# Second halves of attention products added by DMA engines, in an attention and routed-FFN layer

### What does this kernel compute?

```python
q = rope(x @ Wq + bq); k, v = split((x @ Wdown + bdown) @ Wup + bup)   # 16 heads of 16; the "time" axis has length H
att = softmax(einsum('bthd,btgd->bthg', q, k) / sqrt(16))
x = layernorm(x + einsum('bthg,btgd->bthd', att, v).reshape(B, T, 256) @ Wout + bout)
scores = x @ w_router                          # per token; the top 512 of each 1024 go through the FFN
update = sigmoid(top) * (gelu(x[top] @ W1 + b1) @ W2 + b2)
x = layernorm(x with update added to the chosen tokens)
```

### What does the change do?

The 16 features of a query-key product are stored as two halves of 8 in two buffers. A DMA that GpSimd issues adds the second half buffer (128 x 2048 float32, 1 MB) to the first, and VectorE sums 8 features instead of 16. In the same way a DMA adds the second 8 keys of the products with values to the first 8, and TensorE adds up 8 keys (16 transposes) instead of 16 (32). The stages from the softmax on lie one iteration later, those from the sum of values on lie two later; buffers are added for it (three first halves, two second halves, two for the products with values), and room for them comes from sharing other tiles. VectorE takes 4 to 8 heads of the query-key products.

```diff
-    RANK = TB - 1 + 7
+    SOFT, VALUES, SUMS, OUT, NORM, COMPARE, COUNT = 3, 4, 5, 6, 7, 8, 9
+    RANK = TB - 1 + COUNT
...
-        return H - max(0, min(moves, 4) - 1) - len(due_batch("route", i - 1))
+        return max(H - 8, H - 4 - 3 * moves // 2 - len(due_batch("route", i - 1)))
...
-        qk_prod = sb("qk_prod", [P, 2, H * H * DH])
+        QP = H * H * DH // 2
+        qk_prod = sb("qk_prod", [P, 3 + 2, QP])
...
-        pv_prod = sb("pv_prod", [P, H * H * DH])
+        pv_prod = sb("pv_prod", [P, 2, H * H * DH])
...
+        def first_half(T):
+            return T % 3
+
+        def second_half(T):
+            return 3 + T % 2
+
         def products(T, h0, h1):
-            return qk_prod[:, T % 2, h0 * H * DH:h1 * H * DH].rearrange("p (h g d) -> p h g d", h=h1 - h0, g=H)
+            first, second = first_half(T), second_half(T)
+            ap = qk_prod[:, first:second + 1:second - first, h0 * H * DH // 2:h1 * H * DH // 2]
+            return ap.rearrange("p c (h g d) -> p h g c d", h=h1 - h0, g=H)
...
             def sum_values(T):
                 wait(pe, oT_copied, T)
-                for g in range(H):
-                    if g % HALF == 0:
-                        pe.wait_ge(pv_ready, 2 * T + g // HALF + 1)
+                pe.wait_ge(pv_added[T % 2], 16 * (T // 2 + 1))
+                for g in range(HALF):
...
             for i in range(LASTS):
+                T = tile(i, 2)
+                if T is not None:
+                    pool.wait_ge(qk_pool, T + 1)
+                    pool.wait_ge(qk_dve, shares(T + 1))
+                    pool.dma_start(qk_prod[:, first_half(T), :], qk_prod[:, second_half(T), :], accum_op=ALU.add
+                                   ).then_inc(qk_added[T % 2], 16)
                 T = tile(i, 1)
                 if T is not None:
                     hp = pool_heads(i)
                     pool.wait_ge(q_copied, T + 1)
                     pool.wait_ge(kv_copied, T + 1)
-                    wait(pool, logits_ready, T - 1)
+                    wait(pool, logits_ready, T - 2)
+                    wait(pool, qk_added[T % 2], 16 * (T // 2))
...
+                T = tile(i, VALUES)
+                if T is not None:
+                    pool.wait_ge(pv_ready, 2 * (T + 1))
+                    pool.dma_start(pv_prod[:, T % 2, 0:HALF * D], pv_prod[:, T % 2, HALF * D:], accum_op=ALU.add
+                                   ).then_inc(pv_added[T % 2], 16)
...
-                    dve.wait_ge(qk_pool, R_ + 1)
-                    dve.wait_ge(qk_dve, shares(R_ + 1))
-                    dve.tensor_reduce(logits[:, R_ % 2, :], qk_prod[:, R_ % 2, :].rearrange("p (n d) -> p n d", d=DH),
+                    dve.wait_ge(qk_added[R_ % 2], 16 * (R_ // 2 + 1))
+                    dve.tensor_reduce(logits[:, R_ % 2, :],
+                                      qk_prod[:, first_half(R_), :].rearrange("p (n d) -> p n d", d=DH // 2),
                                       AX.X, ALU.add).then_inc(logits_ready, 1)
```

More of the change, by code:

```diff
@@ L31, in build_layer @@
     E, QE = D + 1, D + 2
-    XR, YR, QR, VR, OR = 8, 16, 7, 4, 3
+    XR, YR, QR, VR, OR = 8, 16, 8, 5, 3
     SCALE = float(DH) ** -0.5
     HALF = H // 2
-    RANK = TB - 1 + 7
+    SOFT, VALUES, SUMS, OUT, NORM, COMPARE, COUNT = 3, 4, 5, 6, 7, 8, 9
+    RANK = TB - 1 + COUNT
     SCORE, YSCALE, OSCALE, TOKEN = range(D, D + 4)
@@ L119, in build_layer @@
         b1_sb = sb("b1_sb", [P, FT])
-        router_sb = sb("router_sb", [P, D])
-        router_junk = sb("router_junk", [P, D])
         router_mean = sb("router_mean", [P, 1])
@@ L127, in build_layer @@
         BW, BF, NB, BP = QE, 2 * QE, 3 * QE, 65
-        bias_sb = sb("bias_sb", [BP, QE])
-        bias_less = sb("bias_less", [BP, QE])
-        bias_rest = sb("bias_rest", [BP, QE])
         bias_cut = sb("bias_cut", [BP, 3, QE], BF16)
@@ L169, in build_layer @@
         score_row = sb("score_row", [P, S])
-        beats = sb("beats", [P, 2, S], BF16)
+        beats = sb("beats", [P, S], BF16)
         above = sb("above", [P, 2, TB])
@@ L179, in build_layer @@
         hidT = sb("hidT", [P, FT, K])
+        router_sb, router_junk = hidT[:, 4, 0:D], hidT[:, 4, D:K]
+        bias_sb, bias_less, bias_rest = hidT[0:BP, 5, 0:QE], hidT[0:BP, 6, 0:QE], hidT[0:BP, 7, 0:QE]
         gate_exp = sb("gate_exp", [P, KS])
@@ L182, in build_layer @@
         warm_sb = sb("warm_sb", [P, KS])
-        plus_sb = sb("plus_sb", [P, KS, D])
         out_sb = sb("out_sb", [P, OR, D])
@@ L202, in q_share @@
         def q_share(i):
-            return psD[:, 256:416] if i < 3 else psD[:, 404:500]
+            return psD[:, 256:416] if i < 3 else psD[:, 0:P]
         down_loaded, bdown_loaded, bias_loaded = sem("down_loaded"), sem("bdown_loaded"), sem("bias_loaded")
@@ L216, in build_layer @@
         out_stored = [sem(f"out_stored{n}") for n in range(OR)]
+        qk_added = [sem(f"qk_added{n}") for n in range(2)]
+        pv_added = [sem(f"pv_added{n}") for n in range(2)]
         pool_cleared, consts_ready, dve_consts = sem("pool_cleared"), sem("consts_ready"), sem("dve_consts")
@@ L228, in build_layer @@
                                                         sem("probs_ready"))
-        pv_ready, oT_half, oT_made, oT_copied = sem("pv_ready"), sem("oT_half"), sem("oT_made"), sem("oT_copied")
+        pv_ready, oT_made, oT_copied = sem("pv_ready"), sem("oT_made"), sem("oT_copied")
         attn_made, resid_ready = sem("attn_made"), sem("resid_ready")
@@ L253, in heads @@
         def heads(ap, h0, h1):
-            return ap.rearrange("p (h d) -> p h d", d=DH).unsqueeze(2).broadcast_to([P, h1 - h0, H, DH])
+            return ap.rearrange("p (h c d) -> p h c d", c=2, d=DH // 2).unsqueeze(2).broadcast_to(
+                [P, h1 - h0, H, 2, DH // 2])
         def keys(T, h0, h1):
             ap = kv_sb[:, T % VR, :].rearrange("p (g e) -> p g e", g=H)[:, :, 0:DH]
-            return ap.unsqueeze(1).broadcast_to([P, h1 - h0, H, DH])
+            return ap.rearrange("p g (c d) -> p g c d", c=2).unsqueeze(1).broadcast_to([P, h1 - h0, H, 2, DH // 2])
+        def first_half(T):
+            return T % 3
+        def second_half(T):
+            return 3 + T % 2
         def products(T, h0, h1):
-            return qk_prod[:, T % 2, h0 * H * DH:h1 * H * DH].rearrange("p (h g d) -> p h g d", h=h1 - h0, g=H)
+            first, second = first_half(T), second_half(T)
+            ap = qk_prod[:, first:second + 1:second - first, h0 * H * DH // 2:h1 * H * DH // 2]
+            return ap.rearrange("p c (h g d) -> p h g c d", h=h1 - h0, g=H)
         block = ctx.enter_context(nc.Block(no_gpsimd_drain=True))
@@ L276, in _ @@
             sp.dma_start(bdown_sb[:], bdown).then_inc(bdown_loaded, 16)
-            for T in range(1, 4):
+            for T in range(1, 2):
                 load_xT(T)
@@ L286, in _ @@
             for i in range(LASTS):
-                T = tile(i, -4)
+                T = tile(i, -2)
                 if T is not None:
                     load_xT(T)
-                T = tile(i, 7)
+                T = tile(i, COUNT)
                 if T is not None:
@@ L295, in _ @@
                     sp.wait_ge(scattered[b % 2], 16 * TB * (b // 2 + 1))
-                    wait(sp, plus_ready, KS * (b - 1))
+                    for s in range(KS):
+                        wait(sp, put_done[s], 16 * (b - 1))
                     wait(sp, targeted, b - 1)
@@ L336, in project_values @@
                 pe.wait_ge(lat_copied, T + 1)
-                wait(pe, row_copied, T - 6 + 1)
+                wait(pe, row_copied, T - COMPARE + 1)
                 pe.matmul(psKV[:], latT_sb[:], wup_sb[:], start=True, stop=True).then_inc(kv_made, 1)
@@ L353, in turn_score @@
             def turn_score(i):
-                T = tile(i, 6)
+                T = tile(i, COMPARE)
                 if T is not None:
@@ L421, in sum_values @@
                 wait(pe, oT_copied, T)
-                for g in range(H):
-                    if g % HALF == 0:
-                        pe.wait_ge(pv_ready, 2 * T + g // HALF + 1)
+                pe.wait_ge(pv_added[T % 2], 16 * (T // 2 + 1))
+                for g in range(HALF):
                     for a in range(KD):
-                        mm = pe.matmul(psO[:, a * P:(a + 1) * P], pv_prod[:, g * D + a * P:g * D + (a + 1) * P],
-                                       ident[:], start=(g == 0 and a == 0), stop=(g == H - 1), is_transpose=True,
+                        mm = pe.matmul(psO[:, a * P:(a + 1) * P], pv_prod[:, T % 2, g * D + a * P:g * D + (a + 1) * P],
+                                       ident[:], start=(g == 0 and a == 0), stop=(g == HALF - 1), is_transpose=True,
                                        skip_group_check=True)
-                    if g == HALF - 1:
-                        mm.then_inc(oT_half, 1)
                 mm.then_inc(oT_made, 1)
             def count_beats(i):
-                T = tile(i, 7)
+                T = tile(i, COUNT)
                 if T is not None:
```

(68 more changed lines are left out.)

### Where does the old version spend its time?

One profiled execution on the slowest core, in us unless ns is written; L12 is line 12 of the kernel. 1 busy time (PEld: TensorE's weight loads), 2 busy tenths in 40 slices (PEclk: granted clock), 3 DMA queues, 4 the chain that ended last, 5 costly groups with the idle time before them and its releaser, 6 DMA issues.

```text
span 829.2 us, 15225 instructions
## 1 busy us (share of the span) xinstructions
PE 750.1 (90%) x4567; PEld 594.9 (72%) x4567; DVE 735.6 (89%) x744; ACT 631.1 (76%) x2909; POOL 691.3 (83%) x361
## 2 busy tenths in 40 slices
PE   8778778777899999999999999999999999999997
PEld 4567767666667887678677887678677877678565
DVE  5999999999999999999999999999999999976101
ACT  2678887766987789877997789877997789867343
POOL 3669888989988999999999999999999999984524
PEclk9999998999999999999999999999999999999999
DMA  2300000010101111111111110111111110002200
GB/s 67 128 13 20 26 26 27 27 38 27 53 27 33 39 46 34 45 39 37 49 33 45 39 49 31 46 39 35 51 33 45 40 53 21 33 26 65 78 19 32
DMA packets 30327, 33.46 MB, mean 40 GB/s; under 512 B 4837, under 2 KB 27487, under 8 KB 30246
## 3 DMA queue, kind: packets, MB, share of 16 engines
q1 hardware_dynamic: 24872, 23.22, 9.1%
q0 software_dynamic: 4608, 8.48, 3.0%
q10 hardware_dynamic: 766, 0.79, 0.3%
HBM read 15.61 MB, written 21.10 MB: 44 GB/s over the span
## 4 chain that ended last, share of the span: by engine, by line
POOL 37%; PE 18%; DVE 11%; issue 10%; ACT 4%; POOLq 0%; DVEq 0%; ACTq 0%
POOL qk_prod L712 28%; DVE logits L866 6%; PE psF L400 6%; PE psF L416 5%; PE psO L426 3%; POOL chosen_dram L742 3%; DVE pv_prod L886 2%; POOL row_sb L718 2%; POOL out L769 2%; ACT expo L538 2%; PE psW L350 1%; POOL row_sb L721 1%; PE psQ L330 1%; PE psKV L338 1%; POOL rstd L761 1%
## 5 line engine op out<-in xcount | busy, mean ns | idle before, releaser
L712 POOL TENSOR_TENSOR qk_prod<-q_sb,kv_sb 128x3840 f32<-128x3840 f32 (+3 forms) x64 | 505.8, 7903 | 25.6 <-ACT kv_sb L565 24.6
L538 ACT ACTIVATE expo<-logits,neg_max 128x16 f32<-128x16 f32 x1024 | 299.4, 297 | 41.7 <-DVE neg_max L869 41.3
L426 PE MATMUL psO<-ident,pv_prod 128*128 128x128 f32 x2048 | 254.4, 284 | 41.0 <-DVE pv_prod L886 40.9
L886 DVE TENSOR_TENSOR pv_prod<-psD,kv_sb 128x2048 f32<-128x2048 f32 x128 | 287.3, 2286 | 2.2
L866 DVE TENSOR_REDUCE logits<-qk_prod 128x256 f32<-128x4096 f32 x64 | 282.6, 4416 | 7.2 <-issue 4.8
L426 PEld LDWEIGHTS psO<-ident,pv_prod 128*128 128x128 f32 x2048 | 238.8, 147 | 56.1 <-issue 47.8
L538 ACT ACTIVATION_READ_ACCUMULATOR expo<-logits,neg_max 128x1 f32 x1024 | 195.0, 190 | 0.0
L416 PE MATMUL psF<-w_sb,hidT 128*128 128x256 f32 x512 | 117.1, 383 | 0.0
L400 PE MATMUL psF<-chosenT,w_sb 128*128 128x512 f32 x256 | 116.1, 598 | 0.5 <-ACT hidT L502 0.5
L416 PEld LDWEIGHTS psF<-w_sb,hidT 128*128 128x128 f32 x512 | 95.9, 192 | 16.0 <-issue 0.7
L742 POOL DMA_INDIRECT chosen_dram<-row_sb,route x64 | 65.0, 1016 | 25.7 <-issue 11.3
(11 more groups left out here) (125 smaller groups left out, 841.6 us busy)
## 6 DMA issues: line engine op xcount, KB each, us to landing
xT_sb<-xT SPq DMA_DIRECT2D x64, 128.0 KB, 2.1
out<-out_sb SPq DMA_DIRECT2D x64, 128.0 KB, 2.0
chosen_x<-chosen_dram SPq DMA_DIRECT2D x32, 130.0 KB, 2.2
w_sb<-W SPq DMA_DIRECT2D x2, 1024.0 KB, 6.2
chosen_dram<-row_sb,route POOLq DMA_INDIRECT x64, 2.4
out<-plus_sb,target POOLq DMA_INDIRECT x32, 2.5
wq_sb<-Wq ACTq DMA_DIRECT2D x1, 257.0 KB, 3.3
wout_sb<-Wout ACTq DMA_DIRECT2D x1, 256.0 KB, 4.4
```

The costliest lines, as they stand in the source:

```text
L426: mm = pe.matmul(psO[:, a * P:(a + 1) * P], pv_prod[:, g * D + a * P:g * D + (a + 1) * P], ident[:], start=(g == 0 and a == 0), stop=(g == ...
L538: e = nc.scalar.activation(expo[:, u, h * H:(h + 1) * H], logits[:, u, h * H:(h + 1) * H], ACT.Exp, bias=neg_max[:, u, h:h + 1], accum_out ...
L712: pool.tensor_tensor(products(T, 0, hp), heads(q_sb[:, T % QR, 0:hp * DH], 0, hp), keys(T, 0, hp), ALU.mult).then_inc(qk_pool, 1)
L886: dve.tensor_tensor(pv_prod[:, g0 * D:g1 * D].rearrange("p (g h d) -> p g h d", g=HALF, h=H), weight[:, g0:g1, :].unsqueeze(3).broadcast_t ...
```

### How fast was the old version?

| | before |
|---|---|
| median of three runs | 831.06 us |
| the profiled execution, its time / its span | 831.0 us / 829.2 us |
| busy: TensorE, VectorE, ScalarE, GpSimd | 750.1, 735.6, 631.1, 691.3 us |
| mean granted TensorE clock | 0.977 |
| chain that ended last, by engine | GpSimd 37%, TensorE 18%, VectorE 11%, issue 10%, ScalarE 4% |
| DMA moved | 33.46 MB, mean 40 GB/s |

### Faster or slower?

The kernel now needs 11.1% more time.

The kernel after takes 923.76 us against 830.38 us before, each the median of four runs: slower, ratio 1.1106, 95% interval 1.1059 to 1.1153. The profiled execution took 923.36 us, with a span of 921.6 us.

A forecast was written before the change was run, and what follows sets the result against it. The prediction took VectorE to set the period of about 11.6 us per tile, with GpSimd just behind. From 831 us it took 29 us saved over 64 tiles and added 14 us for start and end: 816 us, range 796 to 890.

The forecast's parts named there:

- a hop on the way of the last tile: Last tile's way: two DMA hops longer, priced by the 1 MB weight load that landed after 6.2 us: 12.4 us.
- an issue on GpSimd: GpSimd per tile: two DMA issues, priced like indirect ones at 1016 ns and a gap of 0.3 us: 2.6 us.
- the DMA share of 0.13: DMA engines in the steady stretch before the change: only a 0.13 share, against VectorE busy 97.40 of 100 us.
- the likeliest case: Whole kernel: 0.45 us saved per tile, 64 times, less 14 us more at start and end: 816 us.
- its strongest way to slower: DMA engines: two adds held 6.2 us each need 12.4 us per 11.6 us period: 895 us; slower by over 1%: 0.40.
- 29 us as saved on the engines: Steady stretch: 0.45 us less per tile, 64 times, from VectorE's shorter reduce minus the heads it takes: 29 us less.
- 14 us as lost in start and drain: Start and last tile: 12.4 us of DMA hops, some microseconds at the start, less shorter reduce and transposes: 14 us more.
- GpSimd seemed to gain next to nothing: GpSimd per tile: gives up 2.75 us of heads, gets 2.6 us of issues; at best gains 0.7 us.

### Why was the prediction wrong?

The prediction was 816 us, a gain of 1.8%; the kernel took 923.76 us, 11.1% longer than before and outside the range.

**The main cause is that the DMA engines became the bound.** An add of 1 MB by DMA holds all 16 of them for 5.23 us. With two adds and 1.64 us of other transfers a tile asks for 12.1 us of DMA work (11.8 us without the loads of the start), while the compute engines after the change ask for 10.86 us. What shows it: with both adds cut to 32 KB (which leaves most of the second halves out of the sums), and every issue, wait, lag and share of heads kept, the kernel took 816.77 us; so adding at full size costs 107 us. With the same bytes moved as plain copies it took 824.34 us, and with one of the two adds at full size 836.02 us. TensorE's granted clock was lower too, 0.898 on average against 0.977 before and 0.956 with both adds cut, and no run holds it fixed; but TensorE was busy only 80.59 of 100 us in the steady stretch and made 9% of the chain that ended last, where waits for DMAs made 33%.

**The step that failed** is the price of the adds. The prediction priced them as a hop on the way of the last tile, by the 6.2 us after which a 1 MB weight load had landed, and as an issue on GpSimd. It read the DMA share of 0.13 as room, and left the time for which 128 adds hold the DMA engines out of the sum of the likeliest case. That time belongs in it like any engine's busy time: 2 x 6.2 us a tile, by the price it used itself, is already above the 11.6 us that it took for the period. The prediction had this as its strongest way to slower, with a period of 12.4 us and a time of 895 us, which lies above the end of its own range, 890. The period measured 12.40 us, but that figure agrees by luck: an add was taken 1 us too dear, the other transfers (1.64 us) were left out, and the DMA engines stood idle for 5% of the time. What the 895 us lack is mostly start and drain, taken at 14 us and measured at 20.8 + 17.0 us.

**Why an add is dear.** In the plain copies a transfer of the same 1 MB held the DMA engines for 2.74 us, and with the addition for 5.23 us, a ratio of 1.91; with one add alone at full size it was 5.33 us, so it is the add's own price and not the crowding of two. That last price comes from the share of GpSimd's queue: 391.2 us, less the 24.9 us of indirect moves and 25.0 us of the 64 small adds (half of 74.8 - 24.9 with both adds cut to 32 KB), over 64. The reading that fits is that an add reads its destination besides its source; the traces show the price and not the reads themselves. The Trainium skill, on the page "Collectives: The Full Stack", section "The bandwidth ceiling: the fold count and why AG ≠ RS ≠ AR", says of a ReduceScatter between cores that its add needs two source reads, and gives a measured ratio of 1.93 between the rate of AllGather, which copies, and its rate; this case's 1.91 is close, on another kind of transfer.

**What the order added.** The two adds were issued 0.6 us apart, so the later one landed 12.6 us after its issue (the median), with both VectorE and TensorE waiting and the DMA engines still idle 7% of the steady stretch. With the add of products with values issued ahead of GpSimd's other work the kernel took 887.49 us, at 12.04 us a tile and a DMA share of 0.98. So 36 us of the loss came from the order of the issues; from there to the 816.77 us of the kernel with both adds cut to 32 KB, 71 us are the load itself.

**The rest of the sum came out near by luck.** The prediction took 29 us as saved on the engines and 14 us as lost in start and drain, 15 us less in all. With both adds cut to 32 KB it was 39.7 us saved (a tile took 10.86 us instead of 11.51, over 61 tiles), 13.0 us lost at the start and 10.7 us in the drain, 16 us less in all. Both terms were too low, and the errors cancel. The saving is VectorE's, which sets the period: its busy time fell from 735.6 to 692.2 us, 0.68 us a tile, where the prediction had worked out 0.55 and took 0.45 because GpSimd seemed to gain next to nothing. GpSimd's busy time fell too, from 691.3 to 656.0 us, 0.55 us a tile; its two issues, taken as 2.6 us with their gaps, have records of 0.96 and 1.16 us and no gap behind them. The drain was near in size and wrong in kind: two hops of 6.2 us were forecast, and adds cut to 32 KB landed after 2.3 and 2.6 us, yet the drain was 10.7 us longer with them. Behind VectorE's last reduce TensorE was busy for 80.28 of 88 us before and for 90.69 of 99 us with the cut adds, so 10.4 us more of its work lay there, which fits the sums of values that now come two iterations after that reduce instead of one. With the full adds the drain was 17.0 us longer.

**What delays the start** was in the diff and was not read out of it. Only the first two tiles' inputs are now loaded ahead of the two weight loads of 1 MB, and the third one's behind them: its issue moved from before 4.7 us to about 22 us. TensorE waited 10.6 us for that input with both adds cut to 32 KB, and 18.2 us with full ones; before, it did not wait for it. That is not all of the delay: with the cut adds the first tile's reduce, earlier than that wait's end, already started 6.0 us later than before (23.38 us against 17.41), one iteration later by the change. No run put the loads back, so how much of the 13.0 us they would return was not measured.

### What carries over to other kernels?

Price a DMA by the time for which it holds the 16 engines, not only by its landing, and add up that time per period as for any other engine: a DMA share of 0.13 says what is free now, not that two 1 MB adds fit. An adding DMA cost 1.91 times a copy of the same bytes here, so 2 MB added per tile took 10.46 us of them, most of a period of 11.5. Where such transfers nearly fill the DMA engines, issue them apart: 0.6 us between two adds cost 36 us here. Two plain copies issued as close did no such harm (10.90 us a tile against 10.86).

### What did the runs show of the hardware?

- The profile counts the bytes of an add once: 142.70 MB in the queue with adds and with plain copies alike. The rate with adds (201 GB/s) is lower than with copies (225 GB/s) although the DMA engines are busy 0.93 of the time with the adds and 0.60 with the copies. The share, not the GB/s, tells that they are full.
- A 1 MB copy within SBUF landed after 4.6 us (that of the products with values; the other, issued 0.6 us behind it, after 7.0 us). The Trainium skill, "DMA: Bandwidth & Descriptors", section "Anatomy of one DMA — SWDGE (gpsimd) path", has a fit of 2.0 us and bytes over 436 GB/s, from which an estimate of 4.4 us follows; the 4.6 us are close to it. An add that had the DMA engines largely to itself took 7.8 us (6.9 us at the least), which that fit doesn't cover.
- The full adds did not slow VectorE's own instructions by a measurable amount: its reduce took 2285 ns with full adds and 2278 ns with adds of 32 KB, its products with values 2286 and 2285 ns.
- An adding DMA also costs GpSimd more to issue than a copy: its records are 0.96 and 1.16 us long, those of the plain copies 0.61 and 0.57 us. The next instruction starts 0.6 us after either, but GpSimd's product behind the issue took 5958 ns with adds of 32 KB and 5405 ns with the copies, so starting early seems to save nothing.
